# Columns by tiles for the centring, image 0's turn in the next block, no second centring, and selection on logits

**Profiler page.** One profiled execution on the slowest core, in us unless ns is written; L12 is line 12 of the kernel. 1 busy time (PEld: TensorE's weight loads), 2 busy tenths in 40 slices (PEclk: granted clock), 3 DMA queues, 4 the chain that ended last, 5 costly groups with the idle time before them and its releaser, 6 DMA issues. The chain is left out here.

```text
span 461.6 us, 8607 instructions; the slowest of 8 cores (457.3 to 461.6 us)
## 1 busy us (share of the span) xinstructions
PE 408.0 (88%) x3484; PEld 180.1 (39%) x3484; DVE 346.8 (75%) x434; ACT 329.3 (71%) x561; POOL 56.4 (12%) x63
## 2 busy tenths in 40 slices
PE   0599999989898989899999999989999999787595
PEld 0377877857521222123333333222333333223453
DVE  2575778783846423555999999999999999998552
ACT  2329769684899989999998889868989895212401
POOL 0675552300370000000000000000000000000000
PEclk9999999999999999999999999999999999999768
DMA  6000000000020000000000000000000000000001
GB/s 183 0 0 4 2 1 1 1 1 0 4 54 0 1 0 4 0 2 2 3 1 3 1 1 1 1 1 1 1 1 1 2 1 1 0 0 2 2 0 72
DMA packets 2034, 4.17 MB, mean 9 GB/s; under 512 B 569, under 2 KB 1129, under 8 KB 1994
## 3 DMA queue, kind: packets, MB, share of 16 engines
q1 hardware_dynamic: 1450, 2.95, 2.1%
q10 hardware_dynamic: 544, 0.66, 0.5%
HBM read 2.13 MB, written 0.84 MB: 6 GB/s over the span
## 5 line engine op out<-in xcount | busy, mean ns | idle before, releaser
L1376 DVE SCALAR_TENSOR_TENSOR b_wid<-b_prob 128x3136 f16<-128x3136 f32 (+1 forms) x50 | 168.2, 3416 | 3.6 <-ACT b_prob L1293 3.6
L1293 ACT ACTIVATE b_prob<-b_psum 128x784 f32<-128x784 f32 (+1 forms) x200 | 152.6, 827 | 22.8 <-PE b_psum L1097 11.7
L1177 PE MATMUL b_psum<-b_prob,b_u_sc 128*32 128x384 f32 (+3 forms) x800 | 86.2, 506 | 1.8 <-ACT b_y_out L1324 1.1
L1097 PE MATMUL b_psum<-right,left 99*128 99x392 f16 (+1 forms) x400 | 85.2, 332 | 1.5 <-ACT b_prob L1293 1.3
L1283 ACT ACTIVATE b_wid<-b_psum 128x1088 f32<-128x1088 f32 (+12 forms) x72 | 73.1, 1027 | 5.9 <-PE b_psum L1106 3.3
L1097 PEld LDWEIGHTS b_psum<-right,left 99*128 99x128 f16 (+1 forms) x400 | 30.4, 98 | 80.9 <-ACT b_prob L1293 65.5
L1106 PE MATMUL b_psum<-right,left 96*128 96x512 f16 (+8 forms) x188 | 45.6, 347 | 11.4 <-ACT b_wid L1283 8.6
L1017 DVE TENSOR_TENSOR b_prob<-b_wid,b_prob 128x1344 f32<-128x1344 f32 (+12 forms) x16 | 17.6, 1118 | 25.7 <-ACT b_wid L1283 25.6
L1654 POOL MEMSET gate<- 96x64 f32 x1 | 0.1, 148 | 288.6 <-POOLq L917 288.6
L1017 DVE TENSOR_TENSOR b_e_sum<-b_wid,b_e_sum 128x1344 f32<-128x1344 f32 (+12 forms) x16 | 19.6, 1240 | 19.2 <-ACT b_wid L1283 19.0
L1144 PE MATMUL b_psum<-b_wid,b_ones 128*32 128x392 f32 (+16 forms) x256 | 33.2, 429 | 0.1
(11 more groups left out here) (314 smaller groups left out, 464.5 us busy)
## 6 DMA issues: line engine op xcount, KB each, us to landing
a_x_cm<-x SPq DMA_DIRECT2D x1, 784.0 KB, 7.0
right<-left SPq DMA_DIRECT2D x3, 196.0 KB, 3.2
w_sb<-w SPq DMA_DIRECT2D x2, 256.0 KB
out<-d_o_all SPq DMA_DIRECT2D x1, 512.0 KB, 2.7
pack<-c_pack ACTq DMA_DIRECT2D x1, 374.0 KB, 9.4
out<-d_o_all SPq DMA_DIRECT2D x1, 288.0 KB, 2.9
b_col_dram<-b_row_sb SPq DMA_DIRECT2D x14, 1.5 KB
pack<-c_pack ACTq DMA_DIRECT2D x1, 131.0 KB, 6.8
```

Source lines behind the costliest of these rows:

```text
L1097: end = pe.matmul(out[:, a, :], left[i][0:rows, t * 128:t * 128 + m], right[i][0:rows, n0 + a * h:n0 + (a + 1) * h], start=True, stop=True)
L1177: end = pe.matmul(y_banks[q * C:(q + 1) * C, k, 0:w], u_sc[0:m, i, t, :], group_columns(prob[n % P_BUFS][0:m], q, k), start=t == 0, stop=F ...
L1293: act.activation(prob[n % P_BUFS][0:m, c * GR:(c + 1) * GR].rearrange("p (a n) -> p a n", a=2), bank_of(JOB["p", n, c])[0:m, :, 0:CH], ACT ...
L1376: dve.scalar_tensor_tensor(wid[n % W_BUFS][0:m, 0:N], p, PSCALE * C1 / C2, p, ALU.add, ALU.mult, accum_out=w_sum[0:m, n:n + 1]).then_inc(w ...
```

**Old kernel.**

| | us |
|---|---|
| median of 3 runs | 463.06 (462.9 to 463.18) |
| the profiled execution | 463.46 |
| its span on the slowest core (6) | 461.6 |
| spans of the other cores | 457.3 to 461.4 |
| busy: TensorE, VectorE, ScalarE, GpSimd | 408.0, 346.8, 329.3, 56.4 |

**Computes.**

```
x = x + window_attention(group_norm(x))          # 7x7 windows, shift 3, 4 heads, 56x56 tokens of 32 channels
t = tokens(x)
n = (t - mean) / sqrt(var + 1e-5)                # by token
un = n / max(|n|, 1e-12)
sim = softmax(un @ un.T / 0.5);  sim = softmax rows + softmax columns
y = n - 0.1 * sim @ n
t = t + (y - mean(y)) / sqrt(var(y) + 1e-6) * w + b
n = (t - mean) / sqrt(var + 1e-5)
probs = softmax(n @ gate_w.T + gate_b, over tokens)     # 16 experts
vals, idx = top 8 tokens of each expert
pooled = sum(vals * n[idx]);  out = expert(pooled)      # 33 -> 128, GELU, 129 -> 32
t = t + scatter_add(out * vals, idx)
```

**Modification.** It has five pieces. (1) `x_un` is copied into `x_tile`, in which the 128 columns of a tile lie side by side, by GpSimd, ScalarE and VectorE; the centring products and the turns read that, behind the small products of the remainder. (2) Image 0's halves are turned at the start of `token_attention`, and not at the end of `window_attention`; image 1's follow it, later than before. (3) Behind the mix the mean is not taken again, since the mixed tokens are already centred. (4) `gates` and `experts` are one block. The best 8 are found among the logits; only those candidates are exponentiated for the choice, the full exponentials come beside it, and the division by the sum is done on the pooled tokens and on the outputs. (5) The second layer's product is one small product for each expert, with a transpose in place of a masked sum, and the turns of the tokens and the idle products stand at other places.

```diff
+        def tile_columns(eng_copy, q0, q1, done):
+            src = x_un[:].rearrange("p i j -> p (i j)")[:, HT * q0:HT * q1].rearrange("p (q t) -> p t q", t=HT)
+            eng_copy(x_tile[:, :, q0:q1], src).then_inc(done, 1)
...
+            pool.wait_ge(packed, 2)
+            tile_columns(pool.tensor_copy, Q_FIRST, Q_TWO, tiled_first)
+            pool.wait_ge(packed, 4)
+            pool.wait_ge(tiled_first, 1)
+            tile_columns(pool.tensor_copy, Q_TWO, Q_THREE, tiled_first)
...
-                    end = pe.matmul(t_banks[k][:, (t - t0) * 128:(t - t0 + 1) * 128], flat[:, t:HFULL:HT], centre[:], start=True, stop=True)
+                    end = pe.matmul(t_banks[k][:, (t - t0) * 128:(t - t0 + 1) * 128], x_tile[:, t, :], centre[:], start=True, stop=True)
...
-                    end = pe.transpose(part_banks[1][k][:, (t - t0) * 128:(t - t0 + 1) * 128], flat[:, t:HFULL:HT], ident)
+                    end = pe.transpose(part_banks[1][k][:, (t - t0) * 128:(t - t0 + 1) * 128], x_tile[:, t, :], ident)
...
+        TURNED = [(0, 0, 0, 6), (0, 1, 0, 7), (0, 1, 1, 3), (0, 1, 2, 6), (0, 1, 3, 7), (0, 0, 1, 6), (0, 0, 2, 7), (0, 0, 3, 6),
+                  (1, 0, 0, 7), (1, 0, 1, 6), (1, 0, 2, 7), (1, 0, 3, 6)]
...
+            turns_behind = {0: (3, 4), 1: (5,), 2: (6, 7), 4: (8, 9), 5: (10, 11)}
+            for at in range(3):
+                turn_chunk(at)
+            for at in range(3):
+                wait_out(pe, at)
...
-                if 1 <= j <= 3:
-                    for k in ((0, 1), (2,), (3,))[j - 1]:
-                        turn_left(k)
-                if j == 4:
-                    pe.wait_ge(left1_ev, len(PC))
+                for at in turns_behind.get(j, ()):
+                    turn_chunk(at)
+                if j == 0:
+                    wait_out(pe, 4)
+                if j == 5:
+                    wait_out(pe, len(TURNED) - 1)
...
             add_mix(0)
-            mean_mixed(0)
             turn_mix(1)
             add_mix(1)
             spread_mixed(0)
-            mean_mixed(1)
-            normed(0)
+            weighted(0)
             spread_mixed(1)
             scaled(0)
+            weighted(1)
             second_centre(0)
-            normed(1)
+            scaled(1)
             second_spread(0)
-            scaled(1)
             second_centre(1)
...
-            dve.tensor_scalar(gate[:], gate[:], over[:], None, ALU.mult).then_inc(v, 1)
-            dve.wait_ge(v, 7)
-            for h in range(HALVES):
-                dve.max(best[:, h], gate[:, h]).then_inc(best_in, 1)
+            dve.wait_ge(l_ev, HALF_IN)
+            dve.max(best[:, 0], gate[:, 0]).then_inc(best_in, 1)
+            dve.wait_ge(l_ev, NCH)
+            dve.max(best[:, 1], gate[:, 1]).then_inc(best_in, 1)
...
+            act.activation(e_cand[:].rearrange("r h q k -> r (h q k)"), cand[:].rearrange("r h q k -> r (h q k)"), ACT.Exp,
+                           bias=npeak[0:EG]).then_inc(e_cand_in, 1)
...
+            left(0)
+            picks(0)
+            left(1)
+            tokens_first(0, 1)
...
+            pe.wait_ge(u_ev, NCH)
             tokens_turned(range(0, TURNS[0]))
...
-            pe.wait_ge(best_in, 2)
-            idle_products(pe, pool_bank[:], ident16, 3)
-            pe.wait_ge(chosen_done, 1)
-            idle_products(pe, pool_bank[:], ident16, 2)
-            for k in (1, 2, 3):
-                pe.wait_ge(picked, k)
-                idle_products(pe, pool_bank[:], ident16, 2)
+            pe.wait_ge(e_cand_in, 1)
+            idle_products(pe, banks[3][:], ident16, 5)
+            pe.wait_ge(e_done, 3)
+            pe.matmul(ps_norm, same_row, norm[:], start=True, stop=True).then_inc(r_mm, 1)
+            idle_products(pe, banks[3][:], ident16, 2)
+            pe.wait_ge(left_out, 1)
+            idle_products(pe, banks[3][:], ident16, 3)
+            pe.wait_ge(picked, 1)
+            idle_products(pe, banks[3][:], ident16, 2)
+            pe.wait_ge(left_out, 2)
+            idle_products(pe, banks[3][:], ident16, 1)
...
-            pe.matmul(ps_o[:].rearrange("p e c -> p (e c)"), hidden[:].rearrange("p q r -> p (q r)"), w2[:].rearrange("h e c -> h (e c)"),
-                      start=False, stop=True).then_inc(o_mm, 1)
+            for e in range(E):
+                end = pe.matmul(ps_o[0:C, 0:EG].rearrange("c (b e) -> c b e", b=IMAGES)[:, :, e], w2[:, e], hidden[:, :, e], start=False, stop=e == E - 1)
+            end.then_inc(o_mm, 1)
+            idle_products(pe, banks[3][:], ident16, 3)
```

More of the change, by code:

```diff
@@ L226, in _ @@
             for name in late:
[L227 removed]
+                rows = d[name].rearrange("o e c -> (o e) c") if name == "w2_b" else d[name]
+                sp.dma_start(res[name][:], rows).then_inc(ld_late, 16)
             sp.dma_start(centre[:], d["c_centre"]).then_inc(ld_centre, 16)
@@ L420, in _ @@
             pe.wait_ge(ld_centre, 16)
-            pe.wait_ge(packed, 13)
+            pe.wait_ge(packed, 10)
+            pe.wait_ge(packed_dve, 3)
             flat = x_un[:].rearrange("p i j -> p (i j)")
-            for k, (t0, t1) in enumerate(TC):
-                for t in range(t0, t1):
-                    end = pe.matmul(t_banks[k][:, (t - t0) * 128:(t - t0 + 1) * 128], flat[:, t:HFULL:HT], centre[:], start=True, stop=True)
-                end.then_inc(un_mm, 1)
             for m, at in ((centre, 0), (ident, IMAGES * C)):
@@ L431, in _ @@
             end.then_inc(un_mm, 1)
+            pe.wait_ge(tiled_first, 2)
+            pe.wait_ge(tiled, 2)
             for k, (t0, t1) in enumerate(TC):
                 for t in range(t0, t1):
-                    end = pe.transpose(part_banks[1][k][:, (t - t0) * 128:(t - t0 + 1) * 128], flat[:, t:HFULL:HT], ident)
+                    end = pe.matmul(t_banks[k][:, (t - t0) * 128:(t - t0 + 1) * 128], x_tile[:, t, :], centre[:], start=True, stop=True)
+                end.then_inc(un_mm, 1)
+            for k, (t0, t1) in enumerate(TC):
+                for t in range(t0, t1):
+                    end = pe.transpose(part_banks[1][k][:, (t - t0) * 128:(t - t0 + 1) * 128], x_tile[:, t, :], ident)
                 end.then_inc(tt_mm, 1)
@@ L439, in _ @@
                 idle_products(pe, ps_o[:], ident16, count)
[L440 to L445, removed]
+            pe.wait_ge(unit_done, 1)
+            idle_products(pe, ps_o[:], ident16, 4)
+            pe.wait_ge(unit_done, 2)
+            idle_products(pe, ps_o[:], ident16, 4)
             pe.wait_ge(lo_done, 1)
[L447 to L466, removed]
+            idle_products(pe, ps_o[:], ident16, 1)
         @block.scalar
@@ L587, in columns_out @@
                 end.then_inc(tt_act, 1)
-            act.copy(t_tm[0:TAIL, :, TILES - 1, :], tail_bank[0:TAIL, IMAGES * C:2 * IMAGES * C].rearrange("p (b c) -> p b c", c=C)).then_inc(tt_act, 1)
+            columns_out(0)
             act.wait_ge(ln_v, 4)
@@ L593, in _ @@
             act.preload_act_table_set(EXP_LN_SET)
-            columns_out(0)
+            columns_out(1)
             act.wait_ge(unit_done, 1)
             for k in (0, 2):
-                act.copy(parts[0][:, :, k, :], un[:, 0]).then_inc(hi_done, 1)
-            columns_out(1)
+                act.copy(parts0[:, :, k, :], un[:, 0]).then_inc(hi_done, 1)
             columns_out(2)
[L600 to L604, removed]
         @block.vector
@@ L783, in _ @@
             dve.wait_ge(hi_done, 1)
[L784 to L788, removed]
+            dve.tensor_tensor(parts0[:, :, 1, :], un[:, 0], parts0[:, :, 0, :], ALU.subtract).then_inc(lo_done, 1)
+            dve.tensor_copy(parts0[:, :, 3, :], parts0[:, :, 0, :]).then_inc(hi_copy, 1)
 PC = [(t, min(t + 8, TILES)) for t in range(0, TILES, 8)]
@@ L958, in token_attention @@
         inv_sd = sb("b_inv_sd", [128, IMAGES * TILES])
-        total, mean, mean2, ssq, var, inv, dev, half = (sb(f"b_tok{i}", [128, IMAGES, TILES]) for i in range(8))
+        total, mean, ssq, inv, dev, half = (sb(f"b_tok{i}", [128, IMAGES, TILES]) for i in range(6))
         psum = ctx.enter_context(nc.psum_tensor("b_psum", [128, 8, BANK], F32))
@@ L984, in token_attention, with wait_out, turned_chunk @@
         block = ctx.enter_context(nc.Block())
-        def turn_bank(k):
-            return psum[:, 6 + k % 2].bitcast(F16)[0:3 * C]
+        TURNED = [(0, 0, 0, 6), (0, 1, 0, 7), (0, 1, 1, 3), (0, 1, 2, 6), (0, 1, 3, 7), (0, 0, 1, 6), (0, 0, 2, 7), (0, 0, 3, 6),
+                  (1, 0, 0, 7), (1, 0, 1, 6), (1, 0, 2, 7), (1, 0, 3, 6)]
+        BY_ACT = 1
+        IMAGE_1 = 8
+        def wait_out(eng, at):
+            if at == BY_ACT:
+                eng.wait_ge(turn_act, 1)
+            else:
+                eng.wait_ge(turn_dve, at + 1 - (at > BY_ACT))
+        def turned_chunk(at):
+            i, side, k, bank = TURNED[at]
+            n0, n1 = 128 * PC[k][0], min(128 * PC[k][1], N)
+            return (left, right)[side][i][0:3 * C, n0:n1], psum[:, bank].bitcast(F16)[0:3 * C, 0:n1 - n0]
```

(103 more changed lines are left out.)

298 lines of the change are left out of this document (122 added, 176 removed).

**After the run.**

| | before | after |
|---|---|---|
| median of the runs, us | 463.12 (462.9 to 463.78) | 454.95 (454.38, 454.63, 455.27, 469.85) |
| the profiled execution, us | 463.46 | 454.63 |
| its span on the slowest core, us | 461.6 (core 6) | 452.8 (core 2) |
| spans of the other cores, us | 457.3 to 461.4 | 450.3 to 452.7 |

Some 8.2 us came off, where 12 had been forecast, to 451.0; 454.95 lies inside the range given.

What follows compares the result with a forecast made beforehand. Serial chains were taken to set the end at three joints: copies and normalisation between attentions, VectorE in the norms, VectorE and TensorE in turn in the experts. 1 + 3.8 + 7.3 off 463.1 gave 451.0 us, range 447.5 to 456.0.

Steps and rivals of the forecast that it cites:

- The joint between the two attentions: Copies and normalisation between the attentions: 2 us off by the centring, about 1 back by the turns, net 1 off.
- the turns in the block of the sums: Second block, image 0's turns ahead of the first exponentials: jobs 1, 5, 6 wait for VectorE; about 1 us lost.
- The centring, priced at 2 us: First joint: 24 products at 0.28 us each fall to 0.17 to 0.2; less about 0.4 for copying, 2 us off.
- net 1 off: First joint: 2 us off by centring with its copy, about 1 us back by turns delaying jobs 1, 5, 6.
- The copy's own price: First joint: the copy by tiles puts back about 0.4 us of what the faster centring products save.
- The norms, priced at 3.8 us: Second joint, behind the mix: VectorE drops per image a 0.98 subtraction, a 0.93 mean and small steps; about 3.8 off.
- The experts, priced at 7.3 us: Third joint: selecting on logits about 5 off, most of the fillers' 2.6 delay, sum over experts 1; some 7 in all.
- two steps of three: Experts: selection on logits about 5 off; filler products 2.6 late, mostly gone; four small transposes replacing the sum, 1 off.
- named only as a doubt: Experts: less than some 7 us gained if fillers still stand in line at the slow clock, 0.43 us each there.

**Why the prediction was right on the whole, and where it was wrong.**

The kernel went from 463.12 to 454.95 us. **The main cause is the new block of gates and experts**: with the two old blocks put back it takes 460.93, 6.0 us more. By the traces the choice among the logits is the largest part of it: the transposes of the choice are out 15.6 us behind the norms on every core, where they took 20.2 to 20.5. The second cause is the norms without the second centring, 4.65 us less in the trace of every core; no run undid them alone. The joint between the two attentions, where most of the diff's TensorE code stands, brought nothing that can be measured: with its two parts (the copy by tiles and the moved turns) both put back the kernel takes 455.19, and the intervals of the two ratios, 0.9829 [0.9813, 0.9845] and 0.9819 [0.9802, 0.9836], cover each other.

**The step that failed: the turns in the block of the sums, priced at "about 1 us goes back".** With the turns alone put back the kernel takes 451.14: they cost 3.8 us (3.4 by the ratios of the runs). The prediction had the mechanism, that jobs (pieces of at most 1536 columns, whose products TensorE makes and whose exponentials ScalarE takes) wait until VectorE has emptied the turned banks, and it named jobs 1, 5 and 6. But it took the size of the wait too small and left out the clock. On core 1, at full clock, ScalarE stood idle 0.72, 0.96, 0.60 and 0.70 us ahead of jobs 1, 5, 6 and 7. The time between marks of the timelines, by kernel, in us:

| from one mark to the next | before | after, cores 1, 3, 4 | after, core 2 | turns put back | turns and tiles put back |
|---|---|---|---|---|---|
| last row maximum to `x_un` complete | 11.25 | 12.4 | 12.4 | 12.4 | 11.24 |
| to the first exponential | 18.36 | 13.6 | 13.6 | 15.0 | 18.57 |
| to the first exponential of 1344 columns | 10.55 (12.03 on three cores) | 13.71 | 16.81 | 10.64 | 10.55 (12.03 on three cores) |
| to the first row of 784 probabilities | 77.35 | 77.6 | 77.6 | 77.36 | 77.35 |
| sum | 117.5 | 117.3 | 120.4 | 115.4 | 117.7 |

The turn saves 1.4 us ahead of the first exponential (15.0 to 13.6) and loses 3.1 in the first eight jobs where TensorE runs at its full clock; with 0.2 lost behind them that is 1.9 us in all, against the forecast 1. On cores 2, 5, 6 and 7 it loses 6.1 to 6.2 in these jobs (core 0 lies between). On core 2 the granted clock was 0.66 and 0.78 over the stretches behind the first exponential, parts of them at the lower of its two levels, 1.2 GHz in place of 2.4. That core ends last. That the records hold two levels agrees with the Trainium skill, "TensorE: Matmul & The Clock Gate", section "What's actually happening", which tells of 1.2 and 2.4 GHz set by how active the engine was; the means between are stretches that hold both. Why the clock fell on these cores and stayed on cores 1, 3 and 4 with the same program is open. Nor does such a core lose all of it for good: cores 2, 5, 6 and 7 kept their clock better at the end and took 12.8 to 13.0 us from the pooled tokens to the end, where cores 1, 3 and 4 took 14.3 to 14.7.

**The centring, priced at 2 us, gave 2.3 at full clock, by two misses that happen to cancel, and 4.05 by the run.** A product of columns side by side takes 2.02/16 = 0.126 us and not the estimated 0.17 to 0.2, for which the prediction shows no row, so the time from the packed columns to the first square root fell from 8.32 to 4.98 us. Against that packing became 1.2 us longer, where 0.4 had been put. In the table the copy by tiles makes 117.7 into 115.4, 2.3 us. With the turns in their old place it makes 455.19 into 451.14, 4.05 us by the runs. The table has part of the difference, 12.03 against 10.64 on three cores, whose clock was 0.62 over the first exponentials without the copy by tiles and 1.00 with it; the rest is not settled. So "net 1 off" for the two together stands against 0.2 by the runs: at full clock the centring's size was about right and the turns cost twice the forecast, and the clock, which the prediction left out here, added to both.

**The copy's own price lay elsewhere than thought.** It was put at 0.4 us behind the packing. The copies on ScalarE and VectorE take 0.49 and 0.33, beside each other. But GpSimd's two copies overlap products of VectorE that read both inputs from SBUF: a product of 0.57 us took 1.85, one of 0.36 took 0.83, and packing became 1.2 us longer. Without GpSimd's copies (those tokens zero) the kernel took 452.75, and the products 0.57 and 0.36 again. The Trainium skill, "SBUF — State Buffer", section "Who interferes with whom", says that a VectorE instruction with two SBUF inputs contends with a GpSimd instruction that reads SBUF, that the port pair which the two share is "an exclusive lock", and that the order of issue decides who blocks. The trace agrees: the products began 0.15 and 0.25 us behind the copies and ended 0.44 and 0.22 behind the copies' ends, so most of their work waited for these.

**The norms, priced at 3.8 us, gave 4.65 in the trace.** VectorE runs there almost without a gap, and the sum of the dropped rows was most of it: read from such a stretch, a sum of rows comes close.

**The experts, priced at 7.3 us, gave 6.0 by the run.** Between the slowest cores two steps of three came near the forecast: the transposes are out 4.7 us sooner behind the norms (forecast 5), the pooled products another 3.1 (forecast 2.6, the idle products that stood in their way), and the rest shrank by 0.3 (forecast 1). That makes 8.1 between the slowest core before and the slowest core after. But only the first of the three is there on every core. The idle products stood in the way on two cores of before alone (3 and 6: 3.9 us from the transposes to the last pooled product, 0.82 on the six others), and the rest grew on cores 0, 1, 3 and 4 of after (14.3 to 14.8 us, against 13.3 to 13.8 before), at a mean clock of 0.66 to 0.69. From the end of the norms to the end of the span it is 35.4 us before and 30.1 after in the mean of the eight, 5.3 off. The part of the gain that the prediction named only as a doubt is the clock: on the slowest core it was 0.61 and 0.55 over the choice and the pooling before, with the idle products 0.43 us apart, and 1.00 after, with 0.22. Without the idle products (and with the turns in their old place) the kernel takes 455.32 in place of 451.14, 3.1 us more by the ratios, though the products that follow them no longer wait for them.

So the forecast total, 451.0, was 4 us short of what was measured: about 0.8 at the joint between the attentions, and some 3 at the norms and the experts, which together give 7.8 us by the run that has these pieces alone (463.01 to 455.19) and not the 11.1 of the sum. What 4.65 and 6.0 add up to, 10.7, isn't reached either. With the old gates and experts and the rest of the change the kernel is only 2.1 us faster than before by the ratio, though its norms are 4.65 shorter: there the idle products stood in the way on five cores, and from the norms to the end it took 36.2 us in the mean, against 35.4. So cores differ in where they lose the clock, and the time is that of the slowest. How the 7.8 is shared by the two is not settled closer than that.

**What to carry to other kernels.**

A piece that moves work into the block that follows has to be priced at the engine that it starves there, here ScalarE behind TensorE, and each piece deserves a run of its own: the change as a whole hid that leaving out one of its five pieces, the moved turns, is 3.4 to 3.8 us faster still. A copy given to an idle engine isn't free when it holds up the engine on the path: two on GpSimd made packing 1.2 us longer here. Idle products that hold TensorE's clock over a wait pay off if they end before the wait does (3.1 us here), and cost if they still run behind it (the pooled products 3.9 us behind their transposes and not 0.82 on two cores of the kernel before). A wait that the slowest core shows may be missing on most others, so a gain read from one core has to be looked for on all eight.

**What the runs showed of the hardware.**

- The centring products, fp32 with 128 columns as weights, took 0.28 us each with the columns 48 bytes apart and 0.126 with them side by side. The transposes of the same columns behind them changed little: 1.28 us for eight in the kernel before (1.16 in the one with turns and tiles put back) and 1.04 with the new layout.
- A VectorE product of two SBUF inputs that took 0.57 us alone took 1.85 beside a GpSimd copy of 1.56 us that had begun 0.15 us earlier.
- With one program, TensorE's granted clock stayed at 1.00 over the first sums on cores 1, 3 and 4 and fell to means of 0.66 and 0.78 on core 2, in the same execution, with 3.78 us busy of the first 4.5 on cores 1 and 2 alike. With the turns put back it was 1.00 on all eight there, and fell to 0.63 to 0.77 on five of them behind the pooled tokens.
